# Local attention from token-by-token window scores, with the stages ahead of the unit loop reordered

### Which function is being tuned?

```python
# x: (8, 512, 256), 16 heads of 16, WIN = 64; q, k, v: (B, 16, 512, 16)
xn = layernorm(x)
q, k, v = split_heads(xn @ Wq), split_heads(xn @ Wk), split_heads(xn @ Wv)
k_c, v_c = blocks_of_16(k) @ Wck, blocks_of_16(v) @ Wcv      # branch 1: 32 compressed blocks
# branch 2: softmax over the keys of the 4 best blocks (out_s); branch 1 gives out_c
wmask = (abs(pos[:, None] - pos[None, :]) <= WIN // 2) & (pos[:, None] >= pos[None, :])
logits_l = where(wmask, einsum('bhtd,bhsd->bhts', q, k) / 4, NEG)
out_l = einsum('bhts,bhsd->bhtd', softmax(logits_l), v)      # branch 3, the local one
gates = softmax(q.mean(heads) @ Wg + bg)                     # 3 gates per token
attn = (gates[0] * out_c + gates[1] * out_s + gates[2] * out_l) @ Wo
# ffn(xn): silu(xn@Wg+bg) * (xn@Wu+bu) @ Wd + bd, plus experts chosen by two top-8 lists per head
out = x + attn + ffn(xn)
```

### What was edited?

In the unit loop, the transposed window scores, the shifts and the "off" part are taken out. The scores of window() are kept instead: VectorE subtracts the row maxima from PSUM into SBUF (wl), ScalarE exponentiates all of it at once, TensorE transposes it in eight f32 transposes (jobs pl0, pl1), and local_values() sums over 64 keys for each group of 32 tokens, in 64 small matmuls. Their values come as a second, sliced copy (vw), loaded by four more transfers a unit. The order of ring K, of VectorE's and ScalarE's steps and of the late loads follows. In the stages ahead, four of the eight batches and the block-diagonal weights are loaded in the projection stage, where their statistics are computed too; some steps of VectorE and GpSimd change places; the first unit's near tensors are loaded before the barrier; and the lead of the unit loop takes two heads' block maxima before its selection.

```diff
+        near_in = [sem("near_in0"), sem("near_in1")]
+        qf = sb("qf", [64, 2, T])
+        kc = sb("kc", [64, 2, P])
+        xt = sb("xt", [P, 2, 2, P])
...
+        def statistics(dve, b):
+            dve.wait_ge(batch_in[b], 16)
+            for i in range(TT):
+                last = nc.vector.bn_stats(stats[:, b, i, :], xin[:, b, i, :])
+            last.then_inc(stat_chain, 1)
+            dve.wait_ge(stat_chain, b + 1)
+            for i in range(TT):
+                last = nc.vector.bn_aggr(mv[:, b, i, :], stats[:, b, i, :])
+            last.then_inc(var_ready, 1)
+
+        def deviation(act, first, last):
+            act.wait_ge(var_ready, last)
+            nc.scalar.activation(std[:, first:last, :], mv[:, first:last, :, 1], ACT.Sqrt,
+                                 bias=eps[:, 0:1]).then_inc(std_ready, 1)
...
+                        (xin[:, 1, :, :], xv[1], batch_in[1]),
                         (dn[:, :, :], down.rearrange("(a p) n -> p a n", p=P), dn_in),
                         (wk[:, :, :], Wk.rearrange("(a p) n -> p a n", p=P), proj_in),
                         (wv[:, :, 0:C], Wv.rearrange("(a p) n -> p a n", p=P), proj_in),
-                        *((xin[:, b, :, :], xv[b], batch_in[b]) for b in range(1, B)),
+                        *((xin[:, b, :, :], xv[b], batch_in[b]) for b in range(2, 4)),
                         (bgb[:, :], bg.rearrange("(o n) -> o n", o=1).broadcast_to([P, 3]), proj_in)):
                     sp.dma_start(dst, src).then_inc(to, 16)
-                sp.wait_ge(cleared, 3)
-                for dst, src in ((wck, Wck), (wcv, Wcv)):
-                    for h in range(8):
-                        sp.dma_start(dst[16 * h:16 * h + 16, :, 16 * h:16 * h + 16],
-                                     src.rearrange("(j d) e -> d j e", d=D)).then_inc(diag, 16)
                 sp.wait_ge(proj_in, 3 * 16)
-                sp.wait_ge(diag, 16 * 16)
...
-                for b in range(1, B):
-                    statistics(b)
-                dve.wait_ge(std_ready, 2)
-                v.reciprocal(rstd[:, 1:B, :], std[:, 1:B, :])
...
+                statistics(dve, 2)
+                statistics(dve, 3)
+                dve.wait_ge(std_ready, 2)
+                v.reciprocal(rstd[:, 1:4, :], std[:, 1:4, :])
...
+                for b in range(4, B):
+                    sp.dma_start(xin[:, b, :, :], xv[b]).then_inc(batch_in[b], 16)
+                for dst, src in ((wck, Wck), (wcv, Wcv)):
+                    for h in range(8):
+                        sp.dma_start(dst[16 * h:16 * h + 16, :, 16 * h:16 * h + 16],
+                                     src.rearrange("(j d) e -> d j e", d=D)).then_inc(diag, 16)
...
+                for name in ("xt", "qf"):
+                    sems, per = by_half[name]
+                    sp.wait_ge(sems[0], per * (B // 2 + 1))
+                sp.wait_ge(stored["kc"].sem, 16 * (B + 1))
+                for dst, src in ((qf[:, 0, :], s_qf[0, 0:64, :]), (kc[:, 0, :], s_kc[0, 0:64, :]), (xt[:, 0, :, :], s_xt[0][:, :, 0:P])):
+                    sp.dma_start(dst, src).then_inc(near_in[0], 16)
...
+                        for a in range(2):
+                            pool.wait_ge(rem_hi.sem, rem_hi.at(t, a + 1))
+                            pool.wait_ge(part_mid.sem, part_mid.at(t, a + 1))
+                            g.tensor_tensor(rem[:, a, :, :], rem[:, a, :, :], parts[:, half, a, 1, :, :],
+                                            ALU.subtract).then_inc(rem_mid.sem, 1)
                         pool.wait_ge(vn_ready.sem, vn_ready.at(t))
                         pool.wait_ge(stored["v"].sem, stored["v"].before(t))
                         g.tensor_tensor(pad[:, 3:4], any_ok[:, 0:1], any_ok[:, 0:1], ALU.add)
                         g.tensor_copy(vo[:, :, :, 0:D], vn[:, :, :].rearrange("p i (h d) -> p i h d", h=H))\
                          .then_inc(vo_ready.sem, 1)
-                        for a in range(2):
-                            pool.wait_ge(rem_hi.sem, rem_hi.at(t, a + 1))
-                            pool.wait_ge(part_mid.sem, part_mid.at(t, a + 1))
-                            g.tensor_tensor(rem[:, a, :, :], rem[:, a, :, :], parts[:, half, a, 1, :, :],
-                                            ALU.subtract).then_inc(rem_mid.sem, 1)
...
+                    deviation(act, 4, B)
+                    s.activation(pad[:, 11:12], eps[:, 0:1], ACT.Exp)
...
+                for b in range(4, B):
+                    statistics(dve, b)
                 values(first)
                 def step(t, n, after):
                     if n:
                         tokens(n)
+                    if t.half == 1:
+                        compressed(Turn(t.pair, 0))
+                    elif t.pair > 0:
+                        compressed_values(Turn(t.pair - 1, 1))
                     gates_in(t)
                     if after:
                         normalize(after.index)
@@ -767,14 +777,15 @@
                         compressed(t)
                     if n:
                         values(n)
-                    if t.half == 0:
-                        compressed(t)
                     gates_out(t)
-                    if t.half == 1:
-                        compressed_values(t)
+                    if t.index == 1:
+                        dve.wait_ge(std_ready, 3)
+                        v.reciprocal(rstd[:, 4:B, :], std[:, 4:B, :]).then_inc(rstd_ready, 1)
+                        dve.wait_ge(rstd_ready, 1)
                 for i in range(B):
                     t = Turn(i // 2, i % 2, tail=(i == B - 1))
                     step(t, t.next() if i + 1 < B else None, t.next(2) if i + 2 < B else None)
+                compressed_values(Turn(B // 2 - 1, 1))
...
+                    pe.wait_ge(diag, 16 * 16)
...
-            k_jobs = ["pcT", "augco", "a0", "off"]
+            k_jobs = ["pcT", "co", "a0"]
             for h in range(HG):
-                k_jobs += [f"s{h}0", f"s{h}1", f"s{h}2"] + [f"a{h + 1}"] * (h < HG - 1) + [f"d{h}"]
-            k_jobs += ["vs", "vl", "ts", "tl"]
+                k_jobs += [f"s{h}0", f"s{h}1", f"s{h}2"] + [f"a{h + 1}"] * (h < HG - 1) + [("pl0", "pl1", "vl", "tl")[h]]
+            k_jobs += ["vs", "ts"]
...
+                          *windows(b, g, half)], late_in[half], N_LATE)
+
+                def windows(b, g, half):
+
+
+                    rows = row(s_v, b).rearrange("i (q w) n -> w (i q) n", w=32)
+                    for base in range(2):
+                        cols = slice(VW * (HG * g + 2 * base), VW * (HG * g + 2 * base + 2))
+                        yield vw[64 * base:64 * base + 32, half, 1:T // 32, :], rows[:, 0:T // 32 - 1, cols]
+                        yield vw[64 * base + 32:64 * base + 64, half, :, :], rows[:, :, cols]
...
-                        K.wait_full(sp, t, "d3")
+                        K.wait_full(sp, t, "s32")
                         load_parts(b, g, half)
-                        K.wait_read(sp, t, "tl")
+                        K.wait_read(sp, t, "ts")
+                        sp.sem_inc(carried, 1)
+                        Y.wait_read(sp, t, "y")
+                        sp.sem_inc(carried, 1)
                         load_late(b, g, half)
...
-                    K.wait_full(act, t, f"d{h}")
-                    K.released(f"d{h}", s.activation(ptl[:, h, :], K.bank(f"d{h}")[:, :], ACT.Exp))
+                    if h < 2:
+                        K.wait_full(act, t, f"pl{h}")
+                        K.released(f"pl{h}", s.activation(pT[:, h, :], K.bank(f"pl{h}")[:, :], ACT.Copy))
+                    elif h == 2:
+                        branch_values(t, 1)
...
+                def window_exp(n):
+                    for j in range(2):
+                        Q.wait_read(act, n, f"m{j}")
+                    flat = wl[:, :, :, :, :].rearrange("p i k b w -> p (i k b w)")
+                    done("wl_exp", s.activation(flat, flat, ACT.Exp))
...
+                def local_scores(n, now=None):
+
+
+                    for j in range(2):
+                        Q.wait_full(dve, n, f"m{j}")
+                        last = v.tensor_reduce(lmax[:, 8 * j:8 * j + 8], Q.bank(f"m{j}")[:, :].rearrange(
+                            "p (n k) -> p n k", k=64), AX.X, ALU.max, negate=True)
+                    cn.link(last)
+                    if now:
+                        K.wait_full(dve, now, "pl1")
+                    for j in range(2):
+                        Q.released(f"m{j}", v.tensor_tensor(
+                            wl[:, :, :, j, :].rearrange("p i k w -> p k i w"),
+                            Q.bank(f"m{j}")[:, :].rearrange("p (k i w) -> p k i w", k=2, i=TT),
+                            lmax[:, 8 * j:8 * j + 8].rearrange("p (k i) -> p k i", k=2)[:, :, :, None].broadcast_to([P, 2, TT, 64]),
+                            ALU.add))
...
                     best_keys(n)
                     key_marks(n)
-                    selection(n, range(TT))
```

(153 more changed lines are left out.)

59 lines of the change are left out of this document (23 added, 36 removed).

### Where does the old version spend its time?

One profiled execution on the slowest core, in us unless ns is written; L12 is line 12 of the kernel. 1 busy time (PEld: TensorE's weight loads), 2 busy tenths in 40 slices (PEclk: granted clock), 3 DMA queues, 4 the chain that ended last, 5 costly groups with the idle time before them and its releaser, 6 DMA issues. The chain is left out here.

```text
span 1595.4 us, 41859 instructions
## 1 busy us (share of the span) xinstructions
PE 1504.4 (94%) x14000; PEld 1099.9 (69%) x14096; DVE 1159.0 (73%) x4543; ACT 973.7 (61%) x1780; POOL 935.3 (59%) x855
## 2 busy tenths in 40 slices
PE   4888849999999999999999999999999999999978
PEld 3566526777777777777777777777777777777757
DVE  5344357888888888888888888888888888888712
ACT  2666506666666666666666666666666666666641
POOL 3644445666666666666666666666666666666620
PEclk7999869999999999999999999999999999999989
DMA  6355660111111111111111111111111111111017
GB/s 189 139 173 178 231 145 29 39 42 38 38 38 38 38 41 41 39 40 38 41 41 41 41 41 41 41 41 41 41 41 41 41 41 41 55 42 42 9 60 251
DMA packets 151612, 105.10 MB, mean 66 GB/s; under 512 B 63336, under 2 KB 145688, under 8 KB 151576
## 3 DMA queue, kind: packets, MB, share of 16 engines
q1 hardware_dynamic: 150768, 104.24, 21.9%
q10 hardware_dynamic: 808, 0.42, 0.2%
HBM read 64.45 MB, written 40.16 MB: 66 GB/s over the span
## 5 line engine op out<-in xcount | busy, mean ns | idle before, releaser
L1128 POOL TENSOR_TENSOR sumxy<-xy 128x1024 f32<-128x1024 f32 x128 | 241.2, 1908 | 0.0
L1365 DVE TENSOR_REDUCE bmax<-q_bank 128x32 f32<-128x512 f32 (+3 forms) x512 | 220.4, 483 | 9.8 <-PE q_bank L1603 7.7
L1218 ACT ACTIVATE pts<-k_bank 128x512 f32<-128x512 f32 (+2 forms) x384 | 177.7, 491 | 50.1 <-PE k_bank L1639 45.6
L1462 DVE SCALAR_TENSOR_TENSOR mw<-sumxy,c,ex 128x1024 f32<-128x1024 f32 x128 | 175.5, 1391 | 3.5 <-issue 3.5
L1152 POOL TENSOR_TENSOR cw<-cw,mw 128x1024 f32<-128x1024 f32 x64 | 150.4, 2350 | 44.8 <-ACT mw L1239 42.3
L1585 PE MATMUL f_bank<-xt,wfg 128*128 128x128 f32 x1024 | 158.6, 282 | 1.8
L1585 PE MATMUL f_bank<-xt,wfu 128*128 128x128 f32 x1024 | 158.7, 277 | 0.0
L1603 PE MATMUL q_bank<-ko,qo 96*128 96x512 bf16 (+3 forms) x512 | 142.8, 306 | 11.9 <-DVE bmax L1365 10.0
L1585 PEld LDWEIGHTS f_bank<-xt,wfu 128*128 128x128 f32 x1024 | 144.5, 191 | 10.0
L1094 POOL TENSOR_TENSOR pad<-pad 128x1 f32<-128x1 f32 x32 | 6.2, 193 | 239.6 <-DVE top L1384 239.6
L1585 PEld LDWEIGHTS f_bank<-xt,wfg 128*128 128x128 f32 x1024 | 139.3, 191 | 10.3
(11 more groups left out here) (232 smaller groups left out, 3594.1 us busy)
## 6 DMA issues: line engine op xcount, KB each, us to landing
qo<-s_qs SPq DMA_DIRECT2D x192, 64.0 KB, 2.2
ko<-s_ks SPq DMA_DIRECT2D x186, 64.0 KB, 2.3
s_qs<-parts SPq DMA_DIRECT2D x8, 768.0 KB, 4.6
s_ks<-parts SPq DMA_DIRECT2D x8, 768.0 KB, 6.3
s_v<-vo SPq DMA_DIRECT2D x8, 544.0 KB, 3.0
vv<-s_v SPq DMA_DIRECT2D x32, 136.0 KB, 2.3
xin<-in_L_attn_x_dram SPq DMA_DIRECT2D x8, 512.0 KB, 9.1
s_xt<-xT SPq DMA_DIRECT2D x8, 512.0 KB, 3.1
```

The source lines that it names most:

```text
L1128: done("sum_done", g_.tensor_tensor(sumxy[:, h, :, :], xy[:, 0, h, 0:XK, None].broadcast_to([P, XK, KEYS]), xy[:, 1, h, None, :].broadcast ...
L1218: last = s.activation(pts[:, h, OFFS[j]:OFFS[j] + n], bank[:, 0:n], ACT.Exp)
L1365: last = v.tensor_reduce(bmax[:, i, h, 0:n], Q.bank(job)[:, o:o + n * BLK].rearrange("p (n j) -> p n j", j=BLK), AX.X, ALU.max)
L1462: done("mw_done", v.scalar_tensor_tensor(mw[:, h, :], sumxy[:, h, :, :].rearrange("p a b -> p (a b)"), c8[:, h, 7:8], ex[:, h % 2, :], ALU ...
```

### What were the times without the change?

| engine | busy us (share of the span) |
|---|---|
| TensorE matmul (PE) | 1504.4 (94%) |
| VectorE (DVE) | 1159.0 (73%) |
| ScalarE (ACT) | 973.7 (61%) |
| GpSimd (POOL) | 935.3 (59%) |

### What happened to the run time?

The kernel now needs 5.4% less time.

The changed kernel takes 1507.82 us (1507.69 to 1512.10, four runs), against 1595.03 us for the kernel before in the same rounds: a ratio of 0.946, with a 95% interval of 0.944 to 0.948. Its profiled execution has a span of 1506.1 us, 89.3 us less than the 1595.4 us of before; by the medians the gain is 87.2 us.

The account below looks back on a forecast made before the run. The prediction took TensorE to bound the unit loop. Net 2.4 us a unit gave 77 us in 32 units, the stages ahead 15 us: 1594 - 77 - 15 = 1502 us, range 1470 to 1538.

Parts of the forecast that it names:

- first step: Unit loop: TensorE, busy 99.48 of 100 us, bounds it; a microsecond of its work removed is nearly a microsecond, 32 times.
- The sizes of the work: Unit loop, TensorE: 4.9 us removed per unit, transposes (1.0) and small matmuls (1.5) added; net 2.4 us, 77 in 32 units.
- the nearest row: Unit loop before the change: 24 of 32 columns started between 808.45 and 808.73, 12 ns each; 1.5 us for the small matmuls.
- No new bound arises: Unit loop: VectorE and ScalarE stay below TensorE despite added work; sliced loads and reordered waits use slack.
- The term ahead of the loop: Stages before the unit loop: about 10 us from the first stage, 3 from early near loads, perhaps 2 from reordering; together 15.
- perhaps 2: Projection stage: the projection reorder gives back perhaps 2 us.
- The way to a slower kernel: Unit loop: non-overlapping small matmuls, 40 ns each, 5.1 us a unit, plus a microsecond of waits; about 1650 us; slower: 0.04.

### Why was the prediction right, and which of its terms were not?

The forecast of 1502 us (1470 to 1538) held: 1507.8 us were measured. That it came so close is in part luck, as two errors of opposite sign met in it, 15 us too much for the unit loop and 12 us too little for the rest. Its first step, that TensorE bounds the unit loop and that TensorE work taken out is time, is the main cause of the result. The old local branch took 4.89 us of TensorE's time in a unit and the new one takes 2.29; the loop of 32 units became 62.0 us shorter, of the 89.3 us that the span lost. That the loop's part comes from the new local branch and the order that goes with it was seen by leaving them out: with only the changes ahead of the loop the kernel took 1571.3 us (ratio 0.984), and its loop 1308.7 us against 1308.8. That it is TensorE's work in that branch rests on two numbers: TensorE was busy 99.48 of 100 us of the loop before, and once VectorE's steps were moved out of its way (below) 2.42 of the 2.60 us of work taken out of a unit were gained. No run took out TensorE work and nothing else.

**The sizes of the work.** Removed: 4.9 us were forecast and 4.89 read. Added: 2.5 us forecast, 2.29 read; the 128 records of the small matmuls start 10 ns apart on average, and 12 ns had been taken from the nearest row.
**"No new bound arises" failed.** The forecast had 77 us from the loop, holding that VectorE stays below TensorE and that the reordered waits use slack. VectorE's busy share did stay below, 88.9 against 98.1 of 100 us, but a share is an average: from the first to the third head of a unit it came too late with the block maxima that free the PSUM banks of the next unit's scores, and TensorE waited. Of the 2.60 us less work in a unit 1.86 were gained (40.91 to 39.05 us), and 0.74 went into waits. Adding 0.88 us of transposes to each unit filled these waits and made a unit only 0.19 us longer (1514.4 us in all), so 0.69 us of a unit was waiting, of which some 0.2 was there before the change. Moving eight of VectorE's selection steps, 1.5 us, to behind the third head, with no work taken out, gave 1489.5 us, a unit of 38.49 us and a loop 79.3 us shorter than before, near the 77 that had been forecast. Moving only the second head's maxima forward moved the wait to the third head and doubled it, 0.43 to 0.84 us, for 1521.4 us. Another 0.25 us a unit is a wait of TensorE for ScalarE's copy of the expert weights, which the local sum had covered; no run tried to remove it.

**The term ahead of the loop was too small.** Forecast were 15 us: 10 from the first stage (9.4 measured), 3 from loading the first unit's tensors before the barrier, and "perhaps 2" from the order in the projection stage. From the first projection to the first unit's scores the changed kernel needed 17.4 us less. VectorE's new order there is worth 6.9 us of the stage (with it put back the kernel took 1515.2 us) and GpSimd's 8.1 us (with it put back 1518.4 us, and ScalarE's wait for GpSimd's remainders at 35.1 us as before, not 18.2), each measured alone. About 6 of the 17.4 us are TensorE doing the same work at a mean granted clock of 0.95 and not 0.92, which neither run gave back. The forecast knew both moves and put them at 2 us together, without a row; the row that would have told, TensorE waiting 16.4 us in that stage for VectorE's copies of the transposed tokens (5.1 us after the change), is among the waits of the kernel before. The early loads show in one gap: from the end of the barrier to the first scores 5.4 us before (209.89 to 215.29) and 2.8 after (185.70 to 188.50), but the barrier itself now came 6.6 us after the last projection matmuls and not 4.9.

So the total was closer than its parts: 15 us too much was forecast for the loop (77 - 62.0), and 12 us too little for the rest (28.5 - 15 - 1.2, the last being what the output stage lost).

**The way to a slower kernel** was that the small matmuls don't overlap and cost 40 ns each, a figure with no row behind it. They overlap, and take 10 ns a record. A cost of another kind was found by issuing them twice (last section).

### What carries over to other kernels?

Count the removed and the added work on the engine that bounds a loop from start to start in the timeline, not by the groups' busy time; here that gave 2.4 us a unit ahead of the change, and 2.60 were read after it. Then ask of the second-busiest engine where in the loop its results are needed, for at 89% it can already hold the first back in one stretch and idle in the next; moving its steps across that border was worth 18 us. And a change of order in a stage where the busiest engine is only 85% busy (TensorE, 60 to 180 us of the kernel before) should be looked up in that engine's waits before it is put at next to nothing.

### What did the runs show of the hardware that was not expected?

With the 64 small matmuls issued twice, 128 more records a unit, 1.31 us of work cost 3.6 us: from the first w0 to the last w1 matmul (215.4 to 1541.1 us) a unit took 42.66 us, and 39.05 in the changed kernel. TensorE stopped in the middle of them for up to 2.62 us with nothing to wait for that the profile shows, 60.6 us in all, and after a gap of 2.62 us the granted clock fell: 0.65 of full speed in a stretch of 4 us, a mix of the levels 1.2 and 2.4 GHz. The queue that brings instructions moved 164 packets and 2.69 MB, against 19 and 0.31 MB in the changed kernel; 145 more packets in 15 passes of the loop are some ten a pass. The reading, argued and not tested alone, is that the loop's body no longer stayed where TensorE's sequencer keeps its instructions and was fetched anew in each pass. The Trainium skill's page "Runtime: NRT & Kernel Launch", section "Instruction fetch mechanics", says that instructions come in blocks of 16 KiB while the current ones run, and that a branch taken to a target outside the pages held forces a fetch before execution goes on. The trace agrees in the size, 2.69 MB in 164 packets being 16.4 KB each. The section also says that the cost of crossing such a block is mostly hidden; if the reading is right, that doesn't hold here, where a unit lost 1.9 us. With eight more transposes a unit the queue still moved 19 packets, with 128 more records 164; which instruction count makes the difference no run here shows.
